# Latent attention: the output projection in three fp16 products of split operands

## The edit

Wo is loaded into space that is free during the setup and split there on VectorE into fp16 high and low parts (a copy and a subtraction). ScalarE's copy of the transposed output writes the fp16 high part, and a new VectorE operation, low_oT, twice for each tile, writes the fp16 low part from the same PSUM bank. The projection is hi x hi + hi x lo + lo x hi, 24 fp16 products for each tile in place of 8 float32 ones. The PSUM bank of the transposes is free again, and the projection may start, once the low part is written and no longer when ScalarE's copy is.

```diff
-        wo = sb("wo", [P, WO_CHUNKS, P])
+        wo_s = sb("wo_s", [P, 2, WO_CHUNKS, P], F16)
...
-        oT = sb("oT", [P, WO_CHUNKS, P])
+        oT_hi, oT_lo = (sb(n, [P, WO_CHUNKS, P], F16) for n in ("oT_hi", "oT_lo"))
...
+                    nc.vector.tensor_copy(wo_s[:, 0, :, :], wo).then_inc(w_high, 1)
-                    dve.wait_ge(w_high, 3)
+                    dve.wait_ge(w_high, 4)
...
+                    nc.vector.tensor_tensor(wo_s[:, 1, :, :], wo, wo_s[:, 0, :, :], ALU.subtract).then_inc(w_high, 1)
...
-                nc.scalar.activation(oT[:, 4 * k:4 * k + 4, :].rearrange("p c q -> p (c q)"), o_turned[:, :], ACT.Copy)\
-                  .then_inc(ot_sb, 1)
+                nc.scalar.activation(oT_hi[:, 4 * k:4 * k + 4, :].rearrange("p c q -> p (c q)"), o_turned[:, :], ACT.Copy)\
+                  .then_inc(ot_hi_ok, 1)
...
+            def low_oT(t, k):
+                dve.wait_ge(ot_hi_ok, 2 * t + k + 1)
+                nc.vector.tensor_tensor(oT_lo[:, 4 * k:4 * k + 4, :].rearrange("p c q -> p (c q)"), o_turned[:, :],
+                                        oT_hi[:, 4 * k:4 * k + 4, :].rearrange("p c q -> p (c q)"), ALU.subtract)\
+                  .then_inc(ot_lo_ok, 1)
...
                     spread_max(t, r % 2)
+                    if positive(t - 1):
+                        low_oT(t - 2, 0)
                     if positive(t):
                         scale(t - 1, (r + 1) % 2)
+                    if positive(t - 1):
+                        low_oT(t - 2, 1)
...
             def transpose_o(t, t2, k):
                 pe.wait_ge(scaled, 3 * t + 3)
                 if positive(2 * t + k):
-                    pe.wait_ge(ot_sb, 2 * t + k)
+                    pe.wait_ge(ot_lo_ok, 2 * t + k)
...
             def outputs(t, last=False):
-                pe.wait_ge(ot_sb, 2 * t + 2)
+                pe.wait_ge(ot_lo_ok, 2 * t + 2)
...
                 for m in range(WO_CHUNKS):
-                    ins = nc.tensor.matmul(y_ps, oT[:, m, :], wo[:, m, :], start=(m == 0), stop=(m == WO_CHUNKS - 1))
+                    o_hi = oT_hi[:, m, :]
+                    o_lo = oT_lo[:, m, :]
+                    nc.tensor.matmul(y_ps, o_hi, wo_s[:, 0, m, :], start=(m == 0), stop=False)
+                    nc.tensor.matmul(y_ps, o_hi, wo_s[:, 1, m, :], start=False, stop=False)
+                    ins = nc.tensor.matmul(y_ps, o_lo, wo_s[:, 0, m, :], start=False, stop=(m == WO_CHUNKS - 1))
```

More of the change, by code:

```diff
@@ L1763, in latent_attention @@
             "xT_ps", "q_ps", "k_ps", "v_ps", "s_done", "mt_done", "low_done", "av_done", "ot_ps", "y_done"))
-        xT_hi_ok, q_hi_ok, k_hi_ok, v_ok, prob_ok, ot_sb = map(sem, (
-            "xT_hi_ok", "q_hi_ok", "k_hi_ok", "v_ok", "prob_ok", "ot_sb"))
+        xT_hi_ok, q_hi_ok, k_hi_ok, v_ok, prob_ok, ot_hi_ok = map(sem, (
+            "xT_hi_ok", "q_hi_ok", "k_hi_ok", "v_ok", "prob_ok", "ot_hi_ok"))
         xT_lo_ok, q_lo_ok, k_lo_ok, max_done, mc_done, lower_done = map(sem, (
             "xT_lo_ok", "q_lo_ok", "k_lo_ok", "max_done", "mc_done", "lower_done"))
-        recip_done, scaled, res_done, stat_done, mv_done = map(sem, (
-            "recip_done", "scaled", "res_done", "stat_done", "mv_done"))
+        ot_lo_ok, recip_done, scaled, res_done, stat_done, mv_done = map(sem, (
+            "ot_lo_ok", "recip_done", "scaled", "res_done", "stat_done", "mv_done"))
         res_biased, eps_done, rstd_done, ln_done = map(sem, ("res_biased", "eps_done", "rstd_done", "ln_done"))
@@ L1782, in latent_attention @@
             wq = tmp("wq", [P, P])
-            wk, wkT = y[:, 0, :, :], oT[:, :, :]
+            wk, wkT = y[:, 0, :, :], prob[:, 0, :, :].rearrange("p h q -> p (h q)").rearrange("p (c q) -> p c q", q=P)
+            wo = y[:, 1, :, :]
             wv = o_sb[:, 0, :, :].rearrange("p h d -> p (h d)")
@@ L1797, in _ @@
                     sp.dma_start(wv, w["Wv"]).then_inc(w_loaded, DMA)
-                    sp.dma_start(wo[:, :, :], w["Wo"].rearrange("(c p) o -> p c o", p=P)).then_inc(w_loaded, DMA)
+                    sp.dma_start(wo, w["Wo"].rearrange("(c p) o -> p c o", p=P)).then_inc(w_loaded, DMA)
                     for k in range(2):
@@ L2143, in _ @@
                 if t == TILES - 2:
+                    low_oT(TILES - 2, 0)
                     scale(TILES - 1, 1)
+                    low_oT(TILES - 2, 1)
+                elif t == TILES - 1:
+                    low_oT(TILES - 1, 0)
+                    low_oT(TILES - 1, 1)
                 residual(t, t % T, GROUPS - 1, GROUPS // 2 - 1, 1)
```

## The program it belongs to

```python
q  = (x @ Wq + bq).reshape(B, T, 16, 8)
k  = (x @ Wk + bk).reshape(B, T, 16, 64)
v  = (x @ Wv + bv).reshape(B, T, 16, 64)
qc = einsum('bthd,dl->bthl', q, Wc)
att = softmax(where(causal, einsum('bthl,bshl->bhts', qc, k) / 8, -inf))
y  = einsum('bhts,bshl->bthl', att, v).reshape(B, T, 1024)
return y @ Wo + bo            # Wo is 1024 x 128: the output projection
```

## Where the time went without the edit

| | |
|---|---|
| time, median of 3 runs (lowest to highest) | 1847.72 us (1845.44 to 1851.83) |
| profiled execution, its own time / its span | 1853.89 us / 1852.2 us |
| TensorE matmul busy, whole span | 1437.4 us (78%) |
| stretch 780 to 1330 us (this stage): TensorE busy | 527.89 of 550.00 us, granted clock 1.00 |
| same stretch: VectorE / ScalarE / GpSimd busy | 307.02 / 223.34 / 76.05 us |
| output projection (L2250), matmuls / weight loads | 130.6 us (x1024, mean 281 ns) / 121.7 us (mean 193 ns) |

### One profiled run, no edit

The page is one execution under the profiler, slowest core; times in us unless marked ns, Lnnn a source line. Parts: engine busy times, 40 slices in busy tenths (PEclk is TensorE's granted clock), DMA queues, the critical chain, the costliest instruction groups (busy, mean ns, idle before and its releaser), DMA issues. The chain is left out here.

```text
span 1852.2 us, 43175 instructions
## 1 busy us (share of the span) xinstructions
PE 1437.4 (78%) x16469; PEld 999.7 (54%) x16469; DVE 1106.2 (60%) x2895; ACT 686.8 (37%) x1042; POOL 529.9 (29%) x571
## 2 busy tenths in 40 slices
PE   3898468888829373599999999999558777746997
PEld 1676335454428252377777667777435444424665
DVE  5888446776748542356556455555436677754675
ACT  1333146555512110344434344343236555522231
POOL 4577500422434202002022022021100243241565
PEclk9999789999965555799999999999869999976898
DMA  1122344555425301222122121120045455432221
GB/s 45 46 85 69 87 88 104 156 136 128 117 76 171 114 1 57 66 47 52 31 59 52 31 58 41 30 59 13 19 104 124 116 152 140 110 93 64 82 88 58
DMA packets 204946, 146.78 MB, mean 79 GB/s; under 512 B 18724, under 2 KB 177667, under 8 KB 204772
## 3 DMA queue, kind: packets, MB, share of 16 engines
q1 hardware_dynamic: 162660, 122.45, 26.4%
q10 hardware_dynamic: 41600, 20.97, 4.0%
q0 software_dynamic: 512, 0.85, 0.2%
HBM read 70.51 MB, written 26.74 MB: 53 GB/s over the span
## 5 line engine op out<-in xcount | busy, mean ns | idle before, releaser
L538 DVE TRANSPOSE_TENSOR_REDUCE l_xattn_mt<-l_xattn_score 128x32 f32<-128x1024 f32 x128 | 159.1, 1243 | 99.5 <-PE l_xattn_score L692 98.0
L479 ACT ACTIVATE l_xattn_prob<-l_xattn_score 128x1024 f32<-128x1024 f32 x128 | 131.0, 1024 | 182.2 <-PE l_xattn_score L707 182.2
L1995 ACT ACTIVATE l_attn_oT<-l_attn_o_turned 128x512 f32<-128x512 f32 x128 | 76.1, 594 | 167.6 <-PE l_attn_o_turned L2239 167.6
L2250 PE MATMUL l_attn_extra<-l_attn_wo,l_attn_oT 128*128 128x128 f32 x1024 | 130.6, 281 | 2.5 <-ACT l_attn_oT L1995 1.9
L1940 POOL TENSOR_SCALAR l_attn_var_eps<-l_attn_mv 128x8 f32<-128x8 f32 x8 | 2.0, 250 | 449.3 <-DVE l_attn_mv L2109 449.3
L2250 PEld LDWEIGHTS l_attn_extra<-l_attn_wo,l_attn_oT 128*128 128x128 f32 x1024 | 121.7, 193 | 13.6 <-issue 8.3
L2058 DVE TRANSPOSE_TENSOR_REDUCE l_attn_mt<-l_attn_score 128x32 f32<-128x1024 f32 x64 | 80.0, 1251 | 73.8 <-PE l_attn_score L2196 73.8
L2229 PE MATMUL l_attn_score<-l_attn_v,l_attn_prob 64*64 64x65 f32 x3584 | 118.4, 219 | 0.0
L2004 ACT ACTIVATE l_attn_prob<-l_attn_score 128x1024 f32<-128x1024 f32 x64 | 65.6, 1024 | 139.1 <-PE l_attn_score L2213 139.1
L2229 PEld LDWEIGHTS l_attn_score<-l_attn_v,l_attn_prob 64*64 64x64 f32 x3584 | 109.6, 134 | 6.0 <-issue 0.2
L692 PE MATMUL l_xattn_score<-q_st,k_st 128*64 128x256 f16 x1024 | 86.7, 295 | 30.4 <-DMA k_st<-l_xattn_k_lo 22.0
(11 more groups left out here) (359 smaller groups left out, 3274.1 us busy)
## 6 DMA issues: line engine op xcount, KB each, us to landing
q_st<-l_xattn_q_hi SPq DMA_DIRECT2D x128, 64.0 KB
k_st<-l_xattn_k_hi SPq DMA_DIRECT2D x32, 256.0 KB, 4.9
l_xattn_num<-l_xattn_av SPq DMA_DIRECT2D x32, 256.0 KB, 5.0
l_xattn_x_res<-after_l_attn ACTq DMA_DIRECT2D x16, 512.0 KB, 4.0
l_xattn_rec<-l_xattn_recs SPq DMA_DIRECT2D x64, 128.0 KB
after_l_xattn<-l_xattn_y SPq DMA_DIRECT2D x16, 512.0 KB, 6.6
l_ffn_x<-after_l_xattn SPq DMA_DIRECT2D x32, 256.0 KB, 2.9
l_xattn_x<-after_l_attn ACTq DMA_DIRECT2D x12, 512.0 KB, 5.2
```

Source lines behind the costliest of these rows:

```text
L479: nc.scalar.activation(prob[:, t2, :], score[t2][:, :, :].rearrange("p a c -> p (a c)"), ACT.Exp)\
L538: nc.vector.tensor_reduce(mt[:, :], score[t2][:, :, :].rearrange("p a (c q) -> p (a c) q", q=32), AX.X, ALU.max, apply_transpose=True).the ...
L2250: ins = nc.tensor.matmul(y_ps, oT[:, m, :], wo[:, m, :], start=(m == 0), stop=(m == WO_CHUNKS - 1))
```

## Expected

The prediction took TensorE to bound the attention stage: 22 us saved over 64 tiles, less 4 us in setup and last tile, made 18 us faster. It forecast 1830 us, range 1814 to 1850.

## Timing with the edit

The kernel now needs 1.4% less time.

The changed kernel takes 1825.03 us (median, 1820.86 to 1826.21), the kernel before 1849.78 us in the same session (1845.44 to 1852.75): a ratio of 0.9864, 95% interval 0.9845 to 0.9884, or 25 us less (1.4%).

What follows compares the result with a forecast made beforehand.

Steps and rivals of the forecast that it cites:

- TensorE bounds the stage: Latent attention stage: TensorE is busy 527.89 of 550.00 us, with a longest regular wait within a tile of 0.40 us.
- a shorter projection shortens each tile by as much: Output projection in every tile: 1.89 us becomes 1.54, saving 0.35 us a tile, 22 us over 64 tiles.
- The spacing of 64 ns for an fp16 product: Output projection on TensorE: 54 ns streaming plus 10 ns overhead per 128-column product, 1.54 us for a tile's 24.
- The way to the slower side: Projection: exposed 0.10 us weight loads make 24 products 2.4 us, 0.5 us a tile more, near 1884 us; chance of slower 0.12.
- VectorE's two subtractions (684 ns each) hide in its waits: Each tile: 667 ns each was forecast, one inside VectorE's 1.27 us wait, the other just in time during the next scores.
- About 2 us for the split of Wo in the setup and 2 for the last subtractions: Setup and last tile: exposed VectorE work, with the last subtractions' waits, costing about 2 us each, 4 together.
- the forecast of 18 us: Whole kernel: net gain, 22 us saved in the projections less 4 us of added cost; chance of faster 0.75.

## Afterwards

### Why the prediction was right

The main cause: in the latent attention TensorE sets the cycle of every tile, and the projection holds it for a shorter time. Eight float32 products took 1.89 us of a tile (1.78 us in the tiles that carry a piece of the next group's work just ahead of the projection, whose matmuls cover the first weight load); 24 fp16 products take 1.34 to 1.35 us, 56 ns each from start to start. A tile step became 8.50 - 7.97 = 0.53 us shorter (9.13 - 8.69 = 0.44 with such a piece), the 63 steps 27.9 us, and the setup and the tail gave 3.8 us back: 24.2 us, where the median fell by 24.75. With a fourth fp16 product in each chunk the steps grew by 0.45 us and the kernel took 1854.82 us against 1852.61 of the kernel before beside it; with two products a step without such a piece fell to 7.53 us and the kernel to 1803.32. The time follows the number of products.

Point by point:

- That TensorE bounds the stage, and that a shorter projection shortens each tile by as much: right. With a fourth product the steps grew by its 0.45 us; with one taken away they lost 0.45 us, but only 0.24 on the average in the 20 steps with a piece, where TensorE then waited for VectorE.
- The spacing of 64 ns for an fp16 product, 54 ns of streaming and 10 ns of overhead: too large. It is 56 ns, so a tile gained 0.44 to 0.53 us and not 0.35, and all 64 projections together 30.0 us (27.9 in the steps, 2.1 in the tail) and not 22. This is the term that was mis-sized, and within it the 10 ns, which no row showed. The 118 ns of a float32 instruction are no sign of such an overhead: they are 1.89 us over 16, in which 0.10 us of the first weight load is spread out; in the tiles where that load is covered the 16 take 1.78 us, 111 ns each, about twice 56. The trace had the better witness in the 0.21 to 0.22 us between 512-column products, a quarter of which is 54 ns. The Trainium skill, "TensorE: Matmul & The Clock Gate", section "Wait — 56ns, not 53.3ns?", gives 55.6 ns for 128 columns at the full clock; the 56 ns here agree. The Trainium skill, on the same page in the section "Back-to-back issue gap", gives about 81 ns for a stream in which each product has a weight load; by that 24 products would have taken 1.94 us, an estimate, and gained nothing. This trace disagrees: with a load ahead of each product it is 56 ns.
- The way to the slower side, a weight load of 0.10 us left exposed before every product: did not happen. The loads are there, 98 ns each, and each runs beside the product before it.
- That VectorE's two subtractions (684 ns each) hide in its waits: right, but for two of the 63 steps that were 0.36 us longer with them. Without them, and all 24 products kept, the usual step stayed at 7.97 us, though VectorE then waited 51.9 us for the scores (27.9 with them); with them beside the float32 products it stayed at 8.50. VectorE is not far from its limit, as the kernel with two products to a chunk shows.
- About 2 us for the split of Wo in the setup and 2 for the last subtractions: both somewhat low. The setup grew by 2.6 us, 1.7 of which are the split on VectorE (from its copy of the biases to its first low part of x it is now 6.51 us and was 4.77). The subtractions cost 3.3 us in the tail, as the kernel without them shows (27.69 against 24.37); the tail grew by 1.2 us only, since its four projections are 2.1 us shorter. So a gain of 30.0 us was put at 22 and a cost of 5.9 at 4. The two misses have opposite signs, and that the forecast of 18 us came near the 25 measured owes something to that.

What stays open is 2.1 us. Of the 63 steps 60 have a projection in them; 40 at 0.53 and 20 at 0.44 would be 30.0 us, and the trace shows 27.9. The missing part lies in three places. In the middle of the loop over groups TensorE stands still for 2.1 to 3.7 us with nothing to wait for that the profile shows, in all six profiled executions; in four of them the granted clock then falls to between 0.50 and 0.54 for some 2 us, in the other two it stays at 1.00. The two steps there took 21.85 us before and 21.58 after the change, a gain 0.8 us smaller than that of two usual steps. The two steps that are longer with the subtractions make 0.7 us. And the second step of all, in which no projection runs yet, was 0.54 us longer. No run was made to find why TensorE stands still in the middle, or what the early step waits for.

### What to carry to other kernels

Where TensorE sets the cycle, price a product by its start-to-start distance, not by its busy time: here the busy time of the projection doubled (130.6 to 271 us) while its cost fell by 0.44 to 0.54 us a tile. A float32 product of 128 columns costs as much here as four fp16 ones (two instructions of 111 ns against 4 x 56 ns), so a three-product split gains about one of the four and a fourth product gives it back. The gain stood here because VectorE made the low parts almost wholly in time in which it would have waited; that has to be looked at first. Look at the last tiles separately: what hides in the cycle is exposed there.

### What the runs showed of the hardware that was not expected

An fp16 weight load of 128x128, 98 ns long, is hidden behind products that start every 56 ns. In the changed kernel every third load brings the same weights again; with two products to a chunk each product has other weights than the one before, and the spacing is 56 ns as well.

With VectorE's low part added to the float32 products, TensorE waited 1.4 to 1.9 us in the tail for each low part, and in the stretches of two of the last three projections the granted clock was 0.78 and 0.65; these took 3.68 and 3.78 us in place of 2.05. The first of them held TensorE for 3.50 us (1317.71 to 1321.21, the start of the transposes behind it), the one at a granted clock of 1.00 for 1.89: nearly twice as long, as between the clock's two levels, 1.2 and 2.4 GHz. In the changed kernel's profile the same waits (1.89, 1.83 and 1.41 us) stand in the tail and the clock stayed at 1.00 up to the last projection. What decides between the two was not found; a few microseconds of spread between otherwise equal kernels may come from it.
